# Four-layer pair kernel: the second layer's right block with its channel innermost, loaded by TensorE without a packing copy

### Which function is being tuned?

```python
xn = layernorm(_gn(x), norm_w, norm_b)
m = mask[..., None]
left = jnp.einsum('bijd,hd->bijh', xn, w_left) * m
right = jnp.einsum('bijd,hd->bijh', xn, w_right) * m
lg = jax.nn.sigmoid(jnp.einsum('bijd,hd->bijh', xn, w_lgate))
rg = jax.nn.sigmoid(jnp.einsum('bijd,hd->bijh', xn, w_rgate))
og = jax.nn.sigmoid(jnp.einsum('bijd,hd->bijh', xn, w_ogate))
left = (left * lg).astype(jnp.bfloat16)
right = (right * rg).astype(jnp.bfloat16)
out = jnp.einsum('bikh,bjkh->bijh', left, right).astype(jnp.float32)
out = layernorm(out, onorm_w, onorm_b) * og
x = x + jnp.einsum('bijh,dh->bijd', out, w_out)
```

### What was edited?

For bf16 (the second layer alone), the right half of the stage and of the block holds a segment as (row, channel) and no longer as (channel, row), so one channel's rows lie 16 elements (32 bytes) apart. The left half keeps runs of 16 rows. GpSimd writes the masked product in three operations (left, both rows; right, one each) where it had one. The copy to `packed`, its tile and its semaphore are gone, and TensorE loads the right block with that stride. VectorE keeps the spreading of the odd channels.

```diff
-                product = sig[:, slot:slot + 2, :].rearrange("p r (c e) -> p c e r", c=4)
+                product = sig[:, slot:slot + 2, :].rearrange("p r (c l n h) -> p l c n h r", c=4, l=2, h=HG)
                 by_g = k["mask"][:].rearrange("p g b i -> p (g b) i")
-                mk = by_g[:, :, bass.ds(m * ROWS, ROWS)].unsqueeze(2).to_broadcast([P, 4, P, ROWS])
-                rows = stage[b].rearrange("p g b l n (h i) -> p (g b) (l n h) i", h=HG)[:, :, :, at:at + ROWS]
-                pool.tensor_tensor(rows, product, mk, ALU.mult).then_inc(c["lr_done"].sem, 2)
+                mk = by_g[:, :, bass.ds(m * ROWS, ROWS)].unsqueeze(2)
+                left = stage[b][:, :, :, 0].rearrange("p g b n (h i) -> p (g b) (n h) i", h=HG)[:, :, :, at:at + ROWS]
+                pool.tensor_tensor(left, product[:, 0].rearrange("p c n h r -> p c (n h) r"),
+                                   mk.to_broadcast([P, 4, P // 2, ROWS]), ALU.mult)
+                for row in range(ROWS):
+                    right = stage[b][:, :, :, 1].rearrange("p g b n (i h) -> p (g b) n i h", h=HG)[:, :, :, at + row]
+                    pool.tensor_tensor(right, product[:, 1, :, :, :, row],
+                                       mk[:, :, :, row:row + 1].to_broadcast([P, 4, P // 2 // HG, HG]), ALU.mult).then_inc(c["lr_done"].sem, 1)
...
+        def right_of(s, h):
+            return right[:, s].rearrange("p b s (i h) -> p b (s i) h", h=HG)[:, :, :, h]
...
-                else:
+                elif not rounded_first:
                     pe.wait_ge(c["packed"].sem, c["packed"](ch + 1))
                 pe.wait_ge(c["o_copied"].sem, c["o_copied"](ch - 3))
                 for jb in range(2):
                     for kb in range(2):
                         stationary = (right_t[:, h % 2, kb, jb * P:jb * P + P] if turned
+                                      else right_of(s, h)[:, kb, jb * P:jb * P + P] if rounded_first
                                       else packed[:, h % RING, kb, jb * P:jb * P + P])
...
             if rounded_first:
-                for ch in range(H):
-                    pack(ch // (2 * HG), ch // HG % 2, ch % HG)
-                    if ch >= 2 and ch % 2 == 1:
-                        spread_out(ch - 2)
-                spread_out(H - 1)
+                for ch in range(1, H, 2):
+                    spread_out(ch)
```

More of the change, by code:

```diff
@@ L966, in triangle @@
         stays = turns == 1
-        packed = ctx.enter_context(nc.sbuf_tensor(f"packed{n}", [P, RING, 2, S], low))
+        packed = None if rounded_first else ctx.enter_context(nc.sbuf_tensor(f"packed{n}", [P, RING, 2, S], low))
         rounded = ctx.enter_context(nc.sbuf_tensor(f"rounded{n}", [P, 4, 2 * S], BF16)) if rounded_first else None
@@ L1118, in triangle @@
             c[f"lr_in{s}"].advance(32 * (turns - 1 + s))
-    for name in ("packed", "tri_done", "o_copied") + (("tr_done", "tr_copied") if turned else ()):
+    for name in ("tri_done", "o_copied") + (() if rounded_first else ("packed",)) + (("tr_done", "tr_copied") if turned else ()):
         c[name].advance(H)
```

### What did one profiled run look like?

One profiled execution on the slowest core, in us unless ns is written; L12 is line 12 of the kernel. 1 busy time (PEld: TensorE's weight loads), 2 busy tenths in 40 slices (PEclk: granted clock), 3 DMA queues, 4 the chain that ended last, 5 costly groups with the idle time before them and its releaser, 6 DMA issues. The chain is left out here.

```text
span 2096.6 us, 40996 instructions
## 1 busy us (share of the span) xinstructions
PE 1779.0 (85%) x10389; PEld 1041.3 (50%) x10389; DVE 1326.5 (63%) x2984; ACT 1372.8 (65%) x2541; POOL 1006.1 (48%) x916
## 2 busy tenths in 40 slices
PE   0899997797998899995599799789799999699776
PEld 0445454685554445453255477633344444588433
DVE  7566666124763677776977388466377778344675
ACT  0577876355996788874499666477577787344554
POOL 0267678003991577776699300089222223000599
PEclk9999999798999999998899899999899999899999
DMA  7357876774996355546399666089547777845599
GB/s 325 123 181 235 246 231 218 268 290 170 366 367 232 101 188 173 187 149 253 135 349 366 242 217 209 32 316 375 193 150 232 234 236 216 296 179 222 187 397 377
DMA packets 326949, 496.17 MB, mean 237 GB/s; under 512 B 22828, under 2 KB 188463, under 8 KB 320439
## 3 DMA queue, kind: packets, MB, share of 16 engines
q1 hardware_dynamic: 326838, 494.93, 68.4%
HBM read 285.12 MB, written 197.13 MB: 230 GB/s over the span
## 5 line engine op out<-in xcount | busy, mean ns | idle before, releaser
L804 POOL TENSOR_TENSOR lo<-xn,hi 128x512 f16<-128x512 f32 x192 | 224.0, 1167 | 374.1 <-DVE hi L736 230.6
L601 PE MATMUL ps<-w_heads,hi 64*128 64x256 f16 x3072 | 294.0, 274 | 10.2 <-DVE sig L750 4.5
L1112 ACT ACTIVATE O<-ps 128x512 f32 (+1 forms) x144 | 151.8, 1054 | 190.5 <-PE ps L1033 190.5
L750 DVE SCALAR_TENSOR_TENSOR sig<-ps,largest,sig 128x512 f32<-128x512 f32 x256 | 180.8, 746 | 142.8 <-ACT sig L664 141.9
L664 ACT ACTIVATE sig<-ps,largest 128x512 f32<-128x512 f32 x384 | 246.2, 692 | 30.7 <-PE ps L601 28.6
L645 ACT ACTIVATE zs<-ps,shift 128x512 f32<-128x512 f32 x192 | 131.9, 687 | 191.4 <-PE ps L569 188.5
L1349 POOL TENSOR_TENSOR shared<-O,out_rs 128x128 f32<-128x128 f32 (+1 forms) x112 | 76.4, 684 | 370.8 <-DVE out_rs L1249 369.8
L601 PEld LDWEIGHTS ps<-w_heads,hi 64*128 64x128 f16 x3072 | 153.9, 95 | 167.1 <-DVE sig L750 67.3
L1397 PEld LDWEIGHTS ps<-ident,shared 128*128 128x128 f32 (+1 forms) x1024 | 120.0, 133 | 225.5 <-issue 96.4
L1397 PE MATMUL ps<-ident,shared 128*128 128x128 f32 (+1 forms) x1024 | 160.8, 282 | 75.6 <-POOL shared L1349 48.9
L601 PE MATMUL ps<-w_heads,lo 64*128 64x256 f16 x1536 | 213.5, 273 | 0.0
(11 more groups left out here) (164 smaller groups left out, 3724.3 us busy)
## 6 DMA issues: line engine op xcount, KB each, us to landing
shared<-left_right SPq DMA_DIRECT2D x34, 2048.0 KB, 12.0
shared<-gate SPq DMA_DIRECT2D x224, 256.0 KB, 4.6
gate<-gates SPq DMA_DIRECT2D x96, 512.0 KB, 2.9
x_dram<-shared SPq DMA_DIRECT2D x192, 256.0 KB, 4.3
shared<-x_dram SPq DMA_DIRECT2D x192, 256.0 KB, 4.7
xs<-x_dram SPq DMA_DIRECT2D x64, 512.0 KB, 4.2
left_right<-stage SPq DMA_DIRECT2D x64, 448.0 KB, 6.0
left_right<-shared SPq DMA_DIRECT2D x64, 448.0 KB, 5.7
```

The costliest lines, as they stand in the source:

```text
L601: last = pe.matmul(PAIR[row][:, g, kb * S:kb * S + S], tokens[half, q % 8, at:at + P], k["w_heads"][half, part, :], start=(step == 0), sto ...
L750: dve.scalar_tensor_tensor(dst, pair(row, 1), k["largest"][:, 1:2], factor, ALU.mult, ALU.mult).then_inc(pair_read.sem, 1)
L804: pool.tensor_tensor(lo[:, q % 8, :], xn[:, q % 2, :], hi[:, q % 8, :], ALU.subtract).then_inc(c["lo_done"].sem, 1)
L1112: act.activation(o_of(ch), ps[h % 4 // 2][:, h % 2, :].rearrange("p (b g i) -> p b g i", b=2, g=2), ACT.Copy).then_inc(c["o_copied"].sem, 1)
```

### How fast was the old version?

| | |
|---|---|
| time, median of 3 runs | 2096.42 us (2095.42 to 2096.94) |
| time of the profiled execution | 2098.47 us |
| its span | 2096.6 us |
| mean granted TensorE clock | 0.958 of full speed |
| busy: PE, DVE, ACT, POOL | 1779.0, 1326.5, 1372.8, 1006.1 us |
| second layer's projection, by its mask multiplies | 697.8 to 959.6 us |
| second layer's triangle, first pack to last spread | 964.6 to 1030.0 us |

### Faster or slower?

Run time stayed within half a per cent, down by 0.25%.

| | before | changed |
|---|---|---|
| median, 18 executions of each | 2092.95 us | 2087.64 us |
| ratio, 95% interval | | 0.9975 (0.9967 to 0.9984) |
| profiled execution | 2098.47 us | 2091.39 us |
| its span | 2096.6 us | 2089.3 us |
| mask multiplies, first start to last end | 697.81 to 959.55 = 261.74 us | 694.86 to 960.03 = 265.17 us |

The changed kernel is faster by 0.25% (0.16 to 0.33%), 5.3 us between the medians. One of its 18 executions took 4700 us; it is in the median and not in the ratio. The last two rows of the table cover the code that was changed: the projection is 3.4 us longer and the triangle 5.9 us shorter, 2.5 us net. The profiled spans differ by more, but in code that is the same in both: 3.0 us ahead of the first mask multiply and 1.9 us behind the start of the output stage.

What follows compares the result with a forecast made beforehand. VectorE's packs were taken to set the triangle's pace: 21 pairs gaining 0.46 us each give 9.7 us, less 0.3 to 0.8 us in the projection, net about -9 us. Forecast 2088 us, 8 in 10 between 2081 and 2102.

Steps and rivals of the forecast that it cites:

- A pace of about 1.35 us: Second layer's triangle: without packs, a pair of channels takes about 1.35 us in place of 1.81.
- The steps should keep their pace: Projection: steps absorb GpSimd's two more operations; only the last ends some 0.3 to 0.8 us later, delaying the stores.
- The price of two more operations: Projection, each step: two more GpSimd starts cost less than 0.8 us, as a 128-element operation takes 0.40 us altogether.
- The first 16 channels gain nothing: Triangle's start: no gain, since VectorE waited 4.60 us after them for the second block's transfer.
- the named risk: TensorE's strided weight load: at 0.33 us, with matmuls waiting, the kernel takes 2119 us; slower given 0.16.
- 21 pairs: Triangle: some 21 pairs of channels behind the first ones gain 0.46 us each, 9.7 us.
- 0.3 to 0.8: Projection's end: the last step ends some 0.3 to 0.8 us later and delays the stores.

### Why was the prediction right, and where it was off?

The forecast was 2088 us from 2096.4, a gain of 8 us; the medians of 18 executions show 5.3. Sense and place were right: the packing copies held the triangle, and taking them away shortens it. Two terms of the sum were not right. Put right, they give a gain of about 2 us, so that the forecast lies as near to the measured time as it does is partly luck.

**The main cause.** The packing copies set the triangle's pace, and their removal is the gain: a pair of channels went from 1.81 to 1.55 us. With that part alone the kernel ran at 0.9970 (0.9957 to 0.9984) of the time before. In the traces the way from the last mask multiply to the output stage went from 70.7 to 65.4 us with it alone, and to 64.8 us in the whole change. Of this the projection gave back 3.4 us (261.7 to 265.2 us), because the mask multiply became three GpSimd operations. So the traces account for 2.5 of the 5.3 us, somewhat less than the interval of the ratio allows (3.3 to 6.9 us). The two parts measured one at a time, 5.9 us gained without the packs and 3.6 us lost with the multiply split, add up to 2.3 us as well. No run located the rest, and its cause stays open; code that is the same in all eight kernels varies more than that from trace to trace (the first mask multiply starts between 693.4 and 697.8 us, and the output stage with what follows takes 1062 to 1068 us).

**"A pace of about 1.35 us" per pair: mis-sized, it was 1.55.** The sum took the largest of what was left on any one engine, GpSimd's spread at 1.19 us and TensorE's matmuls at 1.29 us, and added nothing for VectorE's spread, which till then had its engine while GpSimd paused. Without packs both engines spread all the time, and each spread is recorded at 1.63 us. With all spreads on VectorE and GpSimd idle, one took 0.65 us and a pair 1.29, with the same strided loads. In the kernel before, GpSimd's last spread of a block, nearly alone, took 1.05 us, and VectorE's spread held its engine for 0.53 us while GpSimd paused (1005.69 to 1006.22 us); one after the other that is 1.58 us, close to the 1.55 measured. The Trainium skill, SBUF — State Buffer, section Who interferes with whom, states that VectorE's copies and casts in a two-port mode and GpSimd share one pair of ports, which one instruction holds to its end. The trace agrees in size; no run here shows the mode.

The same was already in the trace before the change: two packs took 0.50 us at 984.10 us, when GpSimd was idle, and 1.36 us beside a spread. Much of the packs' 1.36 us was waiting for GpSimd, and what waits so is not free once another copy stands in its place.

**"The steps should keep their pace": wrong.** The price of two more operations was held under 0.8 us a step, and that was right: a step's mask multiply holds GpSimd some 0.24 us longer. That the steps would absorb it was wrong. The claim rested on an average, 1.16 us of GpSimd idle time before each mask multiply, and idle time of GpSimd did not protect the projection.

In the last ten steps there is next to none. Seven of them went from 3.11 to 3.35 us, and the ten together add 1.9 us. Six times ahead of them, at the end of a batch of eight steps, a step grew from 7.05 to 7.29 us although GpSimd idled 3.73 us in it. VectorE's timeline in one of these steps, before and in the changed kernel:

```profile
749.57 0.48 DVE L709 CAST r_terms<-r 16x512 bf16<-16x512 f32 x1 [0.76 <-ACT r L657]
```

```profile
746.86 0.72 DVE L709 CAST r_terms<-r 16x512 bf16<-16x512 f32 x1 [0.77 <-ACT r L657]
```

GpSimd's mask multiplies before and after it, before and in the changed kernel:

```profile
747.74 2.04 POOL L798 TENSOR_TENSOR shared<-sig,mask 128x1024 bf16<-128x1024 f32 x1 [0.94 <-DVE sig L750]
754.79 2.04 POOL L798 TENSOR_TENSOR shared<-sig,mask 128x1024 bf16<-128x1024 f32 x1 [3.73 <-DVE sig L750]
```

```profile
745.03 1.12 POOL L798 TENSOR_TENSOR shared<-sig,mask 128x512 bf16<-128x512 f32 x1 [0.71 <-DVE sig L750]
752.32 1.12 POOL L798 TENSOR_TENSOR shared<-sig,mask 128x512 bf16<-128x512 f32 x1 [3.73 <-DVE sig L750]
```

VectorE's small cast starts 1.83 us after the multiply in both, while GpSimd is still multiplying, and ends 0.27 us after GpSimd has finished (at 749.78 us, and in the changed kernel, with the last of its three operations, at 747.30). So it ends 0.24 us later, and from its end to the next mask multiply it is 4.74 us in both. That the cast waits for GpSimd is read from these times; no run removed the cast. A batch of eight grew from 34.82 us (719.97 to 754.79) to 35.06 (717.26 to 752.32). The step behind such a batch end, in which GpSimd has no idle time, is longer as well, but the next one gives that back. Six batch ends at 0.24 us (1.4 us) and the last ten steps (1.9 us) make 3.3 of the 3.4 us measured. Splitting the multiply alone, pairs of rows kept, made the kernel 0.20% slower (0.08 to 0.32%) and its projection 266.2 us long.

**"The first 16 channels gain nothing": held.** TensorE ends them 15.6 us after the last mask multiply, where it took 20.0, and then waits 8.94 us for the second block's transfer. GpSimd's first spread of that block starts 26.5 us after the last mask multiply, and before 26.8.

**The strided load, the named risk: small.** 150 ns in place of 104, and nearly hidden behind matmuls. With the changed kernel made to read contiguous weights instead, the pair went only from 1.55 to 1.51 us.

The two misses, 21 pairs at 0.20 us (4 us) and the projection's 3.4 us in place of 0.3 to 0.8, lower the forecast gain from 9 to about 2 us, which is what the two stages of the trace show.

### What carries over to other kernels?

When a copy is taken off VectorE, ask what runs next to it on GpSimd: price what is left from moments when the other engine is idle, and count both one after the other if they will always overlap. An engine's idle time is no slack by itself: look at the steps in which it has none, as at the end of a stage, and at the copies of the other engine that end only when its operation does. When a layout is changed, look at the writer and at every reader: the same three operations writing single elements 32 bytes apart made the kernel 1.3% slower, where taking the packs away made it 0.3% faster.

### What did the runs show of the hardware?

- GpSimd, product of 128x256 elements written in bf16, two in a row: 1.16 us in runs of 16 elements, 1.22 us in pairs (937.93 - 936.71), 2.00 us with single elements 32 bytes apart.
- VectorE, two packs of 128x512 bf16 beside a GpSimd spread: 1.36 us from runs of 16 elements, 1.86 to 1.99 us from elements 32 bytes apart.
- A VectorE cast of 512 bf16 elements to fp32 over 128 partitions and a GpSimd cast of the same size, both running without a pause: 1.55 us per pair of them, each recorded as 1.63 us, where VectorE's came every 0.65 us with GpSimd idle.
- TensorE, 128x128 bf16 weight load: 104 ns packed, 150 ns with 32 bytes from element to element, with matmuls of 256 columns unchanged (273 ns median in both). The Trainium skill, TensorE: Matmul & The Clock Gate, section LDWEIGHTS, estimates a load by its 128 columns alone, P / 1.2 = 107 ns; the packed load agrees, and for the strided one the measurement decides.
- With all spreads on VectorE the kernel ran at 0.9957 (0.9941 to 0.9972) of the time before, and TensorE waited 3.26 us for the reload of a block, where the changed kernel waited 0.33 us.
